# A GNN and top-2 MoE kernel: another order of load waits, small DVE and PE work, and dummy matmuls on PE

## What was changed

In SyncE's stream the waits on the 8 loads of x, with the counts that they give to `x_loaded`, move ahead of the issues of the expert weights and of the 28 small loads. DVE's small reduction to `pair_values`, which waits for all 71 constants of GpSimd, moves from ahead of the second layer to behind the second batch norm; GpSimd's wait on `pair_const` falls from 2 to 1. PE gets 21 dummy matmuls (9, 3, 5 and 4; `keep_clock_up` multiplies a 128x128 identity with 512 columns, bf16) into bank 6, and computes `places(0)` ahead of `residual(3)`, the small bias matmuls and `prepare(1)`. Of the first seven pages, SyncE loads the even ones and ACT the odd ones. DVE normalizes page 2 behind `keep_xt(0)`.

```diff
@@ -250,6 +250,7 @@
         x2_ps = psum[:, 0:2, :]
         x2t_ps = psum[:, 2:4, :]
         gate_ps = psum[:, 4:6, 0:ST * E].rearrange("p u (j e) -> p u j e", e=E)
+        place_banks = psum[:, 6:8, :]
         place_ps = psum[:, 6:8, 0:ST * C2]
         total_ps = psum[0:C2, 4, 0:1]
         first_ps = psum[0:C2, 4, 8:9]
@@ -388,6 +389,10 @@
                               source.rearrange("(k p) -> k p", p=P)).then_inc(vec_loaded, 16)
             for i in range(2, LOADS):
                 load_x(i)
+            for i in range(LOADS):
+                sp.wait_ge(x_load[i], 16)
+                sp.sem_inc(x_loaded, G // LOADS)
+
             sp.dma_start(wg_raw[:], wg).then_inc(fw_loaded, 16)
             sp.dma_start(bg_sb[:], bg.unsqueeze(0).to_broadcast([P, E])).then_inc(fw_loaded, 16)
             sp.dma_start(fw_view[:, :, 0:FH], fw1.rearrange("e d h -> d e h")).then_inc(fw_loaded, 16)
@@ -401,10 +406,6 @@
                 sp.dma_start(fb2_pairs[rows, 0, :], fb2[a:a + 1, :].to_broadcast([count, D])).then_inc(pair_loaded, 16)
                 sp.dma_start(fb2_pairs[rows, 1, :], fb2[a + 1:E, :]).then_inc(pair_loaded, 16)
 
-            for i in range(LOADS):
-                sp.wait_ge(x_load[i], 16)
-                sp.sem_inc(x_loaded, G // LOADS)
-
             def pad_dma(c):
                 _, values = nc.values_load_multi_w_load_instructions(
                     pad_at[c:c + 1, 0:1], engines=[SP_ENGINE], min_val=0, max_val=ROWS - PAGE,
@@ -417,6 +418,14 @@
             sp.wait_ge(pad_ready, 1)
             for c in range(0, C2, 2):
                 pad_dma(c)
+
+            def load_first_page(b):
+                r = b % ROWS_RING
+                _, values = nc.values_load_multi_w_load_instructions(
+                    block_table[b:b + 1, 0:1], engines=[SP_ENGINE], min_val=0, max_val=ROWS - PAGE,
+                    skip_runtime_bounds_check_because="the table is made from counts of tokens")
+                sp.dma_start(page[:, r], rows_dram[bass.ds(values[0], PAGE), :]
+                             ).then_inc(page_loaded[r], 16)
 
             def load_weights(b):
                 w = b % W_RING
@@ -432,6 +441,12 @@
             sp.wait_ge(fw_loaded, 5 * 16)
             for b in range(W_RING - 1):
                 load_weights(b)
+            sp.wait_ge(first_rows_written, 16)
+            for u in range(2):
+                sp.wait_ge(row_sent[u], TILES // 2 * 16)
+                sp.wait_ge(pad_sent[u], C2 // 2 * 16)
+            for b in range(0, PAGES_AHEAD, 2):
+                load_first_page(b)
             for b in range(W_RING - 1, NB):
                 load_weights(b)
             for r in range(OUT_RING):
@@ -578,7 +593,7 @@
             assert made == DISPATCH_CONSTS, made
             pool.wait_ge(pair_loaded, len(SEGMENTS) * 4 * 16)
             pool.tensor_tensor(fb2_sum[:], fb2_pairs[:, 0, :], fb2_pairs[:, 1, :], ALU.add).then_inc(pair_const, 1)
-            pool.wait_ge(pair_const, 2)
+            pool.wait_ge(pair_const, 1)
             pool.tensor_copy(fb2_parts[:, 0, :], fb2_sum[:]).then_inc(fb2_step, 1)
             pool.wait_ge(fb2_step, 1)
             pool.tensor_tensor(fb2_rest[:, 0, :], fb2_sum[:], fb2_parts[:, 0, :], ALU.subtract).then_inc(fb2_step, 1)
@@ -768,7 +783,7 @@
             for u in range(2):
                 act.wait_ge(row_sent[u], TILES // 2 * 16)
                 act.wait_ge(pad_sent[u], C2 // 2 * 16)
-            for b in range(PAGES_AHEAD):
+            for b in range(1, PAGES_AHEAD, 2):
                 load_page(b)
             for b in range(NB):
                 if b + PAGES_AHEAD < NB:
@@ -901,9 +916,6 @@
             batch_norm(0, HT, h_mv[:, :, 0], vec[:, names["gg1"]:names["gg1"] + HT],
                        vec[:, names["gbe1"]:names["gbe1"] + HT], 1)
             dve.memset(counts[:, 0, :], 0.0).then_inc(counts_zeroed, 1)
-            dve.wait_ge(dispatch_const, DISPATCH_CONSTS)
-            dve.tensor_reduce(pair_values[:, 1:3], picked_cols[:], AX_X, ALU.add).then_inc(pair_const, 1)
-
             with dve.Fori(0, PAIRS) as i:
                 for u in range(2):
                     g = i * 2 + u
@@ -1008,6 +1020,8 @@
                 with nc.allow_low_precision(reason="one term of the sum is not zero, and it is whole"):
                     dve.tensor_reduce(slot[:, i % 2], own_slot[:], AX_X, ALU.add).then_inc(slot_ready, 1)
 
+            dve.wait_ge(dispatch_const, DISPATCH_CONSTS)
+            dve.tensor_reduce(pair_values[:, 1:3], picked_cols[:], AX_X, ALU.add).then_inc(pair_const, 1)
             for g in range(2):
                 x2_stats(g)
                 x2_means(g)
@@ -1080,9 +1094,9 @@
 
             norm_page(0)
             norm_page(1)
-            norm_page(2)
             dve.wait_ge(bias_ready, 1)
             keep_xt(0)
+            norm_page(2)
             keep_xt(1)
             for s in range(NB + 2):
                 if s >= 2:
@@ -1193,6 +1207,9 @@
                 if g >= 2:
                     pe.wait_ge(x2_ready, g - 1)
                 pe.matmul(o.rearrange("p (j d) -> p j d", j=J), ident[:], group_tiles(g), start=True, stop=False)
+                if g == 0:
+                    pe.wait_ge(wgc_ready, 1)
+                    keep_clock_up(9, place_banks[:, 0])
                 pe.wait_ge(y_normed, g + 1)
                 for j in range(J):
                     c = slice(j * P, (j + 1) * P)
@@ -1245,15 +1262,25 @@
 
             residual(0)
             residual(1)
-            prepare(0)
+            keep_clock_up(3, place_banks[:, 0])
+            turn_x2(0)
+            turn_x2(1)
+            keep_clock_up(5, place_banks[:, 0])
+            gate_scores(0)
+            gate_scores(1)
             residual(2)
+            keep_clock_up(4, place_banks[:, 0])
+            places(0)
             residual(3)
             pe.wait_ge(fb2_step, 5)
             pe.wait_ge(y_ready, G)
             for h in range(3):
                 ins = pe.matmul(fb2_ps, stack_one(h), fb2_parts[:, h, :], start=(h == 0), stop=(h == 2))
             ins.then_inc(fb2_done, 1)
-            for i in range(PAIRS):
+            prepare(1)
+            residual(4)
+            residual(5)
+            for i in range(1, PAIRS):
                 if i + 1 < PAIRS:
                     prepare(i + 1)
                 places(i)
```

## What the kernel has to compute

```python
# x (32, 256, 128), adj (256, 256); layer norm over the last axis, eps 1e-5
def gnn(f):                                  # f = layernorm(x)
    A = adj + eye; dinv = rsqrt(row sums + column sums - diagonal)
    agg = einsum('nm,bmd->bnd', A * dinv[:, None] * dinv[None, :], f)
    h = relu(batchnorm(agg.reshape(-1, 128) @ W1.T + b1, g1, be1))    # 256 wide
    return batchnorm(h @ W2.T + b2, g2, be2)                         # 128 wide
def ffn(f):                                  # f = layernorm(x), 8 experts, top 2
    _, idx = top_k(f @ Wg + bg, 2)
    mask = one_hot(idx, 8).sum(-2)
    h = gelu(f @ W1[e] + b1[e])              # for each expert e, 256 wide
    return sum over e of mask[:, e] * (h @ W2[e] + b2[e])
x = x + gnn(layernorm(x)); x = x + ffn(layernorm(x))
```

## Where the time went without the edit

| what | value |
|---|---|
| median of 3 runs | 435.29 us (429.96 to 436.19) |
| the profiled execution: its own time, its span | 432.18 us, 430.4 us |
| busy in the span: PE, DVE, ACT, POOL | 354.3, 222.1, 202.0, 207.1 us |
| granted PE clock, share of full: 24 to 40 us; 128 to 135; 135 to 142; 142 to 148 | 0.56; 0.91; 0.60; 1.00 |
| starts of `aggregate` on the chain (L1137) | 32.16, 38.39, 41.52, 44.64 us |
| x and expert weights: DMA share 0 to 12, 12 to 16, 16 to 24, 24 to 40 us | 0.90, 1.12, 0.95, 0.01 |
| SyncE's issues after the last load of x (L391 to L402) | 10.94 to 28.12 us |
| row scatters (L600), 64 | 963 ns each, then 0.3 us idle; 147.35 to 226.90 us |
| first page: waits over, first `up` on PE (L1294) | 229.55 us, 234.58 us |
| PE busy in 250 to 400 us, clock there | 150.00 us, 1.00 |

### Profiler output for the unedited kernel

How to read it: one execution, slowest core, us unless ns; L and a number is a source line. 1 busy time by engine, 2 the same in 40 slices (tenths; PEclk the granted TensorE clock), 3 DMA queues, 4 the chain that set the end, 5 groups by cost and what they waited for, 6 DMA issues and landing times.

```text
span 430.4 us, 9355 instructions
## 1 busy us (share of the span) xinstructions
PE 354.3 (82%) x2436; PEld 303.3 (70%) x2437; DVE 222.1 (52%) x843; ACT 202.0 (47%) x536; POOL 207.1 (48%) x292
## 2 busy tenths in 40 slices
PE   5409999969988989983302999999999999999990
PEld 4308888624446767763202999999999999999990
DVE  6236996827856498887501334434444444344320
ACT  2403667556853444433000655555555555555550
POOL 5604888090010277777771254454554544544541
PEclk9957999998997989887555899999999999999996
DMA  8910000000000011111375556666666566666420
GB/s 280 331 32 0 2 0 1 2 6 0 0 0 2 13 53 57 53 57 53 94 190 159 174 183 186 199 192 190 198 192 188 181 203 194 188 187 197 149 75 0
DMA packets 56926, 47.97 MB, mean 111 GB/s; under 512 B 8312, under 2 KB 54654, under 8 KB 56882
## 3 DMA queue, kind: packets, MB, share of 16 engines
q1 hardware_dynamic: 36386, 31.54, 22.8%
q10 hardware_dynamic: 15536, 7.37, 7.1%
q0 software_dynamic: 4960, 8.54, 6.0%
HBM read 13.06 MB, written 12.25 MB: 59 GB/s over the span
## 4 chain that ended last, share of the span: by engine, by line
PE 64%; POOL 16%; issue 6%; SPq 6%; DVE 3%; ACT 1%; DMA 1%; POOLq 0%; ACTq 0%; DVEq 0%
PE psum L1311 20%; PE psum L1294 19%; POOL rows_dram L600 14%; PE psum L1137 6%; PE psum L1176 6%; PE psum L1285 2%; PE psum L1147 2%; PE psum L1146 2%; PE psum L1148 2%; SPq L378 1%; PE psum L1307 1%; PE psum L1199 1%; SPq L395 1%; PE psum L1195 1%; PE psum L1215 1%
## 5 line engine op out<-in xcount | busy, mean ns | idle before, releaser
L753 ACT ACTIVATE hid<-psum,fb_block 128x128 f32<-128x128 f32 x364 | 103.8, 368 | 90.4 <-PE psum L1294 90.4
L606 POOL DMA_INDIRECT out_dram<-out_page,page x91 | 89.3, 982 | 104.5 <-DVE out_page L1078 103.6
L1311 PE MATMUL psum<-fw_all,hid 128*128 x728 | 101.2, 283 | 0.0
L1294 PE MATMUL psum<-xt,w_ring 128*128 128x128 f32 x728 | 98.0, 279 | 0.6 <-DVE xt L1072 0.6
L1294 PEld LDWEIGHTS psum<-xt,w_ring 128*128 128x128 f32 x728 | 90.3, 195 | 0.9 <-DVE xt L1072 0.9
L1311 PEld LDWEIGHTS psum<-fw_all,hid 128*128 128x128 f32 x728 | 89.1, 193 | 1.1
L600 POOL DMA_INDIRECT rows_dram<-h_space,slot x64 | 61.6, 963 | 41.0 <-DVE slot L1009 21.8
L1078 DVE TENSOR_TENSOR out_page<-psum,page 128x128 f32<-128x128 f32 x91 | 26.6, 292 | 67.0 <-PE psum L1311 67.0
L1072 DVE COPY xt<-psum 128x128 f32<-128x128 f32 x91 | 26.4, 292 | 42.9 <-PE psum L1285 42.9
L1137 PE MATMUL psum<-a_t,phase_buf 128*128 128x256 f32 x128 | 32.3, 399 | 16.2 <-DVE xt_lo L844 16.2
L1137 PEld LDWEIGHTS psum<-a_t,phase_buf 128*128 128x128 f32 x128 | 24.9, 200 | 22.2 <-issue 18.4
(11 more groups left out here) (183 smaller groups left out, 462.4 us busy)
## 6 DMA issues: line engine op xcount, KB each, us to landing
w_ring<-fw_all SPq DMA_DIRECT2D x182, 128.0 KB
page<-rows_dram ACTq DMA_DIRECT2D x91, 66.0 KB
x_sb<-in_x_dram SPq DMA_DIRECT2D x8, 512.0 KB, 6.5
out_dram<-out_page,page POOLq DMA_INDIRECT x91
fw_all<-in_L_ffn_W_dram SPq DMA_DIRECT2D x1, 1024.0 KB, 8.4
fw_all<-in_L_ffn_W_dram SPq DMA_DIRECT2D x2, 512.0 KB, 9.3
rows_dram<-h_space,slot POOLq DMA_INDIRECT x64, 2.3
rows_dram<-pad_rows SPq DMA_DIRECT2D x15, 66.0 KB, 3.1
```

The costliest lines, as they stand in the source:

```text
L606: pool.indirect_dma_start(out=out_rows, out_offset=bass.IndirectOffsetOnAxis(ap=page_tokens[:, b % ROWS_RING, TOKEN:TOKEN + 1], axis=0), i ...
L753: act.activation(hid[:, b % 2, c, :], hid_ps[:, b % 2, k, f, :], ACT.Gelu, bias=fb1_block[:, c, b:b + 1]).then_inc(gelu_done, 1)
L1294: ins = pe.matmul(hid_ps[:, b % 2, k, f, :], w_ring[:, w, k, f * P:(f + 1) * P], xt[:, b % NORM_RING], start=True, stop=True)
L1311: ins = pe.matmul(o, hid[:, b % 2, c, :], down_weight(experts[k], f), start=False, stop=(c == 2 * FT - 1))
```

## Timing with the edit

The kernel now needs 6.3% less time.

| | before | after |
|---|---|---|
| median (10 runs each) | 433.93 us | 406.76 us |
| lowest, highest | 429.82, 436.19 | 403.46, 409.65 |
| the profiled execution: time, span | 432.18, 430.4 | 407.73, 405.9 |
| busy: PE, DVE, ACT, POOL | 354.3, 222.1, 202.0, 207.1 | 350.2, 221.8, 202.0, 207.3 |

The ratio after to before is 0.9373, 95% interval [0.9333, 0.9414]: faster by 6.3%.

The account below looks back on a forecast made before the run. GpSimd's 64 scatters set the pace after the first slots, then PE with 91 pages. Sum: 14.5 + 3.1 + 3.4 + 6.0 - 0.9 + 0.8 = 26.9 us, 435.3 to 408.4 us, range 402 to 416.

Parts of the forecast that it names:

- The early stall, 14.5 us of wait and 3.1 us of low clock: Ahead of the group loop: moved counts start it 14.5 us earlier, and PE's clock not falling gives 3.1 us more.
- The reduction that held up the second layer, 3.4 us: Second layer: DVE's reduction waits 6.8 us for GpSimd's constants, PE stands 3.4 us behind it; these 3.4 us go.
- First ranks, 6.0 us earlier: Ahead of the first scatter: with ranks first and clock up, slots end near 140.5 instead of 146.4 us, 6.0 us earlier.
- 0.5 us lost at the second pair: Second pair's slots come about when GpSimd has done 8 scatters (10.1 us), so 0.5 us may be lost.
- The dummies, a cost of at most 0.4 us, taken off the sum: PE's added dummy matmuls fill waits and cost at most 0.4 us.
- 0.8 us from two queues and the later page 2: First pages: two queues, and page 2 behind the first transposed copy, bring the page loop 0.8 us forward.
- The page loop keeps its clock of 1.00: Page loop, 180 us or so: the sum takes off nothing for a clock below the 1.00 it had before.
- The way to a slower time: Page loop granted say 0.84 clock after less idling: costs 34 us, ends about 442 us; slower by over 2% given 0.01.

## Looking back

### Why the prediction was right, and in which terms it was off

The main cause of the outcome is the early stall. In the kernel before, SyncE gave out the counts of x only behind the issues of the expert weights and 28 small loads, DVE waited 14.5 us for them and PE 16.2 us for DVE. With the counts ahead of these issues the first batch norm is done 16.8 us earlier: 14.2 us of wait and 2.6 us of slow clock behind it. With that one part undone in the changed kernel it came 16.5 us later, and the kernel took 422.6 us instead of 406.8.

The prediction, 408.4 us by a sum of 26.9 us, lay 1.6 us above the measured median of 406.76; the medians are 27.2 us apart. Of the 1.6 us, 1.4 come from its starting point, 435.3 us by 3 runs, where 10 runs have 433.93. Term by term:

- *The early stall, 14.5 us of wait and 3.1 us of low clock.* Measured 16.8 us. Both parts held: the first group behind the stall started 14.2 us earlier, and from there to the batch norm it took 2.6 us less. The clock part was sized a little high, and it varies: with the late counts put back the clock rose sooner behind the stall, and holding it at 1.00 with 70 more dummies through the stall saved 2.2 us of that stretch.
- *The reduction that held up the second layer, 3.4 us.* Measured 5.3 us. The mechanism was right, the size too small: the step that failed is taking PE's wait alone. The clock stood at 0.55 to 0.60 in the 4 us behind that wait, worth 1.9 us (64 matmuls at 624 ns, later 594). No run puts the reduction back alone, but with only the late counts put back this stretch stayed at 32.7 us against 38.0 before, so the gain is not part of the early stall's. The prediction had counted such a tail behind the long stall and forgot it behind the short one.
- *First ranks, 6.0 us earlier.* Measured 6.7 us: from the first y normalized to the first scatter 21.2 us before and 14.5 after. With PE's old order put back it is 18.8 us, with only the dummies left out 14.6, with both undone 22.9 (in that profile the clock fell earlier than before). So the order alone brings all of the gain, and the dummies alone would bring a part of it; the two don't add up.
- *0.5 us lost at the second pair.* This term was mis-sized by the most. GpSimd's ninth scatter idled 3.53 us in the changed kernel and with the late counts put back, and 1.87 us in three other kernels with the new order: without the dummies, with all pages loaded by ACT, and with the late counts and the clock held up. In the two profiles with 3.53 the clock fell in the stretch ahead of it (0.50 at 124 to 126 us in the changed kernel), in the three with 1.87 it stayed at 1.00. Less the 0.3 us between any two scatters, the loss is 1.6 to 3.2 us. With the old order there is no such wait. The new order puts the first pair's ranks ahead of work that the second pair needs: half of its residual, its turned tiles and its gates, and the third pair's residual and preparation, now stand between the first ranks and the second on PE, and 8 scatters at 1.26 us don't cover them. So of the 4.3 us that the order wins at the first scatter with the dummies in place, 1.1 to 2.7 us last.
- *The dummies, a cost of at most 0.4 us, taken off the sum.* They cost nothing that can be measured, and in the new order they bring nothing either: without the 21 of them the kernel took 406.66 us. In the old order they were worth 3.2 us (407.60 us with them, 410.85 without).
- *0.8 us from two queues and the later page 2.* In the changed kernel's profile this stretch was 1.0 us longer. In five other kernels with the split it was 7.1 to 7.3 us against 7.4 before, a gain of 0.1 to 0.3 us, and with all pages on ACT's queue 6.5 us. The step that failed is taking SyncE's queue as free: it issued weights until after the rows had landed, so page 0 went out 0.7 to 1.5 us behind page 1. Without the split there is a gain of 0.9 us (7.4 to 6.5), which the split takes back for the most part; that it comes from the later page 2 is likely, as nothing else was changed there, but no run undoes that alone.
- *The page loop keeps its clock of 1.00.* It did: PE was busy for 150.00 us of the 150 from 225 to 375 us, at 1.00. The way to a slower time that the prediction named, a page loop with less clock, did not come.

The sum came out closer than its terms: the clock tail behind the short stall (+1.9), the ranks (+0.7) and the dummies (+0.4) stood against the early stall (-0.8), the second pair (-1.1 to -2.7) and the first pages (-0.5 to -1.8). That the errors cancelled is luck, not knowledge.

Not settled: whether a fall of the clock in a given stretch can be forecast. It went with 1.7 us at the ninth scatter between executions of kernels with the same code on PE up to there.

### What to carry to other kernels

Look at what a semaphore's increment stands behind in its engine's stream: here data had landed and the word of it waited 14.5 us behind issues of loads that nobody needed yet. Price a stall of PE by its idle time and by the slow stretch behind it, at every stall and not at the largest alone. When a step is pulled forward in a chain that is later paced by another engine (here 8 scatters for each pair), check the second item too: part of what the first gains is given back there.

### What the runs showed of the hardware

- The granted clock can differ between two executions of the same stream. Two kernels had the same PE instructions up to 105 us and the same 2.04 us wait of PE just ahead of that; from 105 to 109 us the clock stayed at 1.00 in one and was 0.59 in the other. The Trainium skill, "TensorE: Matmul & The Clock Gate", Part 1, says that the monitor's window runs free and doesn't start with the kernel; by that rule, these two traces agree.
- A wait of PE of 3.4 us in which the granted clock still read 1.00 was followed by 4 us at 0.55 to 0.60 (0.50 from 96.5 to 99.5 us): the price shows in the stretch behind the wait, not in it.
- GpSimd's indirect scatters kept a pace of 1.26 us (0.96 us and 0.30 us idle) in every kernel here, but for the wait at the ninth under the new order; from the first to the last of 64 starts it was 79.9 us before, and 79.9 us with the old order put back.
